# The last image of a ternary convolution: another order of products, residuals and row pieces

## The edit

In the last image TensorE multiplies A0 A1 B0 B1 A2 B2 A3 B3 in place of A0 to A3 and then B0 to B3 (a letter is a product, a number a bank). VectorE adds the residual in four pieces (half 0 even and odd, half 1 even and odd) in place of two, in the order even, odd, and writes `y` of the second half bank by bank for even rows too. SyncE waits for both row kinds of bank 2 ahead of the bank 2 store, and for both of bank 3 ahead of the last.

```diff
@@ store_last
-                    sp.wait_ge(even_done, img.half(1, 1, 1))
-                    sp.wait_ge(last_rows_done, p + 1)
+                    for of in last_rows_done:
+                        sp.wait_ge(of, p + 1)
                     sp.dma_start(to[:, 2 * COLS:cut], y[:, 2 * COLS:cut]).then_inc(y_stored[img.buf][1], 16)
+                    sp.wait_ge(even_done, img.half(1, 1, 1))
                     sp.wait_ge(odd_done, img.half(1, 1, 1))
@@ add_last_residual
-                    rows = x_sb[img.buf][:].rearrange("p (b r o) w -> p b r o w", b=BANKS, o=2)[:, :, :, odd, :]
-                    nc.vector.tensor_tensor(t[:], t[:], rows, ALU.add).then_inc(last_residual, 1)
+                    b = slice(2 * h, 2 * h + 2)
+                    rows = x_sb[img.buf][:].rearrange("p (b r o) w -> p b r o w", b=BANKS, o=2)[:, b, :, odd, :]
+                    nc.vector.tensor_tensor(t[:, b], t[:, b], rows, ALU.add).then_inc(last_residual, 1)
@@ last_output_rows
-                        dve.wait_ge(last_bank_done, p + 1)
+                        dve.wait_ge(last_bank_done[odd], p + 1)
...
-                    dve.wait_ge(last_residual, 2 * p + (1 if odd else 2))
+                    dve.wait_ge(last_residual, 4 * p + 2 * (b0 // 2) + odd + 1)
@@ emit of VectorE, last image
-                        add_last_residual(now, ODD)
-                        add_last_residual(now, EVEN)
+                        for odd in (EVEN, ODD):
+                            add_last_residual(now, 0, odd)
                         last_output_rows(now, 0, 2, EVEN, even_done)
-                        last_output_rows(now, 2, 4, EVEN, even_done)
                         last_output_rows(now, 0, 2, ODD, odd_done)
-                        last_output_rows(now, 2, 3, ODD, last_rows_done)
+                        for odd in (EVEN, ODD):
+                            add_last_residual(now, 1, odd)
+                        last_output_rows(now, 2, 3, EVEN, last_rows_done[EVEN])
+                        last_output_rows(now, 2, 3, ODD, last_rows_done[ODD])
+                        last_output_rows(now, 3, 4, EVEN, even_done)
                         last_output_rows(now, 3, 4, ODD, odd_done)
@@ emit of TensorE
-                        for b in range(BANKS):
-                            multiply(now, A, b)
+                        multiply(now, A, 0)
+                        multiply(now, A, 1)
+                        if nxt:
+                            multiply(now, A, 2)
+                            multiply(now, A, 3)
                         pe.wait_ge(lo_ready[B], now.count(plus=1))
                         pe.wait_ge(d_ready, now.count(plus=1))
...
                         multiply(now, B, 0)
                         multiply(now, B, 1)
-                        multiply(now, B, 2, done=None if nxt else last_bank_done)
+                        if not nxt:
+                            multiply(now, A, 2, done=last_bank_done[EVEN])
+                        multiply(now, B, 2, done=None if nxt else last_bank_done[ODD])
+                        if not nxt:
+                            multiply(now, A, 3)
```

More of the change, by code:

```diff
@@ L148, in conv_preact_kernel @@
         half_residual_added = sem("half_residual_added")
-        last_bank_done = sem("last_bank_done")
-        last_rows_done = sem("last_rows_done")
+        last_bank_done = [sem(f"last_bank_done{j}") for j in (EVEN, ODD)]
+        last_rows_done = [sem(f"last_rows_done{j}") for j in (EVEN, ODD)]
         last_rows_stored = sem("last_rows_stored")
@@ L254, in store_last @@
                     cut = 2 * COLS + 2 * BANK_COLS
+                    for of in last_rows_done:
+                        sp.wait_ge(of, p + 1)
+                    sp.dma_start(to[:, 2 * COLS:cut], y[:, 2 * COLS:cut]).then_inc(y_stored[img.buf][1], 16)
                     sp.wait_ge(even_done, img.half(1, 1, 1))
-                    sp.wait_ge(last_rows_done, p + 1)
-                    sp.dma_start(to[:, 2 * COLS:cut], y[:, 2 * COLS:cut]).then_inc(y_stored[img.buf][1], 16)
                     sp.wait_ge(odd_done, img.half(1, 1, 1))
@@ L642, in add_half_residual, with add_last_residual @@
                     nc.vector.tensor_tensor(y, y, x, ALU.add).then_inc(half_residual_added, 1)
-                def add_last_residual(img, odd):
+                def add_last_residual(img, h, odd):
                     if p:
```

## What the kernel has to compute

```python
# x: (32, 128, 56, 56) float32
g = x.reshape(B_, 32, C_ // 32, H_, W_)          # group norm over 32 groups, no affine
m, s = mean(g), var(g)                           # per image and group
v = ((g - m) / sqrt(s + 1e-5)).reshape(x.shape)
wq = ternary(weight)                             # +Wp[0], -Wn[0] or 0, by a threshold
out = conv3x3(v, wq, padding=1) + bias
return x + out
```

## Where the time went without the edit

| what | us |
|---|---|
| time, median of 3 (561.44 to 563.65) | 561.8 |
| span of the profiled execution | 559.9 |
| TensorE busy (matmul) | 530.8 (95%) |
| VectorE busy | 540.4 (97%) |
| ScalarE busy | 508.4 (91%) |
| GpSimd busy | 159.9 (29%) |

### Its profile

The page is one execution under the profiler, slowest core; times in us unless marked ns, Lnnn a source line. Parts: engine busy times, 40 slices in busy tenths (PEclk is TensorE's granted clock), DMA queues, the critical chain, the costliest instruction groups (busy, mean ns, idle before and its releaser), DMA issues.

```text
span 559.9 us, 9357 instructions
## 1 busy us (share of the span) xinstructions
PE 530.8 (95%) x3233; PEld 319.8 (57%) x3233; DVE 540.4 (97%) x507; ACT 508.4 (91%) x485; POOL 159.9 (29%) x105
## 2 busy tenths in 40 slices
PE   1898999999999999999999999999999999999994
PEld 0554565565656556555655655565565556556552
DVE  4998999999999999999999999999999999999995
ACT  4899999999999999999999999999999999999850
POOL 2021333312333321233332133333213333212330
PEclk9999999999999999999999999999999999999998
DMA  8539899999999999999999999999999999997765
GB/s 284 217 116 236 251 293 290 289 262 270 323 274 323 302 275 284 289 292 295 312 300 262 288 300 291 294 302 301 286 296 274 293 311 309 278 275 184 174 174 235
DMA packets 27960, 152.63 MB, mean 273 GB/s; under 512 B 3488, under 2 KB 3488, under 8 KB 27936
## 3 DMA queue, kind: packets, MB, share of 16 engines
q1 hardware_dynamic: 18576, 102.77, 48.5%
q0 software_dynamic: 8784, 48.98, 45.0%
q10 hardware_dynamic: 576, 0.59, 0.3%
HBM read 100.94 MB, written 51.38 MB: 272 GB/s over the span
## 4 chain that ended last, share of the span: by engine, by line
PE 46%; DVE 30%; issue 19%; ACT 2%; DMA 1%; DVEq 1%; ACTq 0%
PE odd_rows L786 23%; PE even_rows L786 22%; DVE parts L617 15%; DVE y L632 9%; DVE plane L583 1%; DMA x<-in_x_dram 1%; DVE newton L606 1%; DVE norm_scale L612 1%; ACT junk L440 1%; DVEq L158 0%; DVE neg_var L595 0%; DVE rstd L601 0%; PE odd_rows L777 0%; ACT junk L408 0%; PE odd_rows L772 0%
## 5 line engine op out<-in xcount | busy, mean ns | idle before, releaser
L786 PE MATMUL odd_rows<-parts,w_lhsT 128*128 128x385 f16 (+1 forms) x1536 | 266.1, 330 | 3.4 <-DVE parts L617 3.1
L786 PE MATMUL even_rows<-parts,w_lhsT 128*128 128x385 f16 (+1 forms) x1536 | 265.6, 330 | 2.9 <-DVE parts L617 1.9
L617 DVE SCALAR_TENSOR_TENSOR parts<-plane,norm_scale,parts 128x1568 f16<-128x1568 f32 x127 | 233.8, 1844 | 1.8 <-ACT parts L394 1.8
L331 POOL TENSOR_TENSOR plane<-x 128x1512 f32<-128x1512 f32 x31 | 105.8, 3413 | 374.3 <-DVE parts L617 374.3
L786 PEld LDWEIGHTS even_rows<-parts,w_lhsT 128*128 128x128 f16 x1536 | 150.1, 98 | 108.3 <-DVE parts L617 2.6
L394 ACT ACTIVATE parts<-plane,norm_scale 128x1568 f16<-128x1568 f32 x127 | 199.8, 1596 | 9.7 <-ACT plane L434 5.2
L786 PEld LDWEIGHTS odd_rows<-parts,w_lhsT 128*128 128x128 f16 x1536 | 147.9, 99 | 102.7 <-DVE parts L617 4.4
L440 ACT ACTIVATE junk<-x,negmean 128x3136 f16<-128x3136 f32 x32 | 92.9, 2904 | 0.1
L400 ACT ACTIVATE junk<-x 128x3136 f16<-128x3136 f32 x31 | 87.0, 2806 | 0.0
L632 DVE SCALAR_TENSOR_TENSOR y<-even_rows,out_scale,d_sb 128x784 f32<-128x784 f32 x62 | 63.7, 1027 | 0.0
L632 DVE SCALAR_TENSOR_TENSOR y<-odd_rows,out_scale,c_sb 128x784 f32<-128x784 f32 x62 | 63.6, 1026 | 0.0
(11 more groups left out here) (66 smaller groups left out, 111.3 us busy)
## 6 DMA issues: line engine op xcount, KB each, us to landing
x<-in_x_dram SPq DMA_DIRECT2D x64, 784.0 KB, 11.1
out_dram<-y SPq DMA_DIRECT2D x63, 784.0 KB, 5.5
y<-in_x_dram POOLq DMA_DIRECT2D x61, 784.0 KB, 12.1
out_dram<-y SPq DMA_DIRECT2D x2, 392.0 KB, 4.7
y<-in_L_conv_weight_dram ACTq DMA_DIRECT2D x1, 576.0 KB, 6.6
wp_sb<-in_L_conv_Wp_dram ACTq DMA_DIRECT2D x1, 0.5 KB, 7.6
wn_sb<-in_L_conv_Wn_dram ACTq DMA_DIRECT2D x1, 0.5 KB, 8.0
bias_sb<-in_L_conv_bias_dram ACTq DMA_DIRECT2D x1, 0.5 KB, 7.7
```

The source lines that it names most:

```text
L331: nc.gpsimd.tensor_tensor(plane[B][:, 0:PAIRS - 1, :], even[:, 0:PAIRS - 1, :], even[:, 1:, :], ALU.subtract).then_inc(plane_ready[B], 1)
L617: nc.vector.scalar_tensor_tensor(part(img, j, LO), plane[j][:], norm_scale[:, b_slice(img)], part(img, j, HI), ALU.mult, ALU.subtract).the ...
L786: ins = nc.tensor.matmul(product_ps(odd, b, b + 1)[:, 0, :, to:to + n], w_lhsT[:, prod, kw, :], part(img, prod, which)[:, b * BANK_ROWS:(b ...
```

## Expected

The prediction took the last image's late first-half store, slow next issue and full DMA engines to set the end, not VectorE. An unchanged last issue landing 0 to 1 us earlier summed to -0.4 us: 561.4 us, range 560.4 to 562.5.

## Timing with the edit

About level: a run takes 0.16% less time than it did.

The changed kernel took 561.0 us, the median of 14 runs (560.7 to 562.69); the kernel before took 562.1 us beside it, the median of 14 runs (560.7 to 563.65). The ratio is 0.9984, with a 95% interval of 0.9976 to 0.9992. Of 562.1 us that is 0.9 us less, with an interval of 0.4 to 1.3 us: a small gain, and a real one. (The two medians lie 1.1 us apart.)

A forecast was written before the change was run, and what follows sets the result against it.

The forecast's parts named there:

- the change acts only in the last 14 us: Last image: only the last 14 us count; the late first-half store and slow next issue, not VectorE's last piece, set the end.
- VectorE would idle 0.8 us for ScalarE's copy of `d_sb`: VectorE, last image: the even residual waits for ScalarE's copy ending at 546.54 us, some 0.8 us idle after the half residual.
- the first half would be stored at about 550.4 us: SyncE, last image: after four half residuals and two outputs the first half is stored at about 550.4 us, 1.9 us earlier.
- four bank pieces would bring VectorE's end to 554.2 to 554.6 us: VectorE, second half of last image: four pieces of about 0.6 us, ending at 554.2 to 554.6 us, 1 us later.
- TensorE would end within 0.3 us of before: TensorE, last image: same products, B0 waits for the copy just as A1 ends, so the end stays within 0.3 us.
- the bank stores would meet no backlog: DMA engines, last image: the first half's 2.1 us transfer is over by about 553.2 us, so bank stores meet no backlog.
- The forecast's way to the other side: Last store: VectorE's later end plus a slow bank 2 issue delay it to 555.2 us, giving 562.5 us.
- the last store would be issued at 554.3 to 554.7 us: Last store: issued at 554.3 to 554.7 us, as before, with only its own 1.0 us of data, landing 0 to 1 us earlier.
- in sum 0.4 us: Whole kernel: the predicted net gain, -0.4 us, giving a forecast of 561.4 us.

## Afterwards

### Why the prediction was right, and where its sum was short

The main cause of the outcome: the first half of the last image is stored 1.9 us earlier (issued at 550.35 us in place of 552.26), so its transfer is all but over before the bank stores' data move, and the last store no longer stands behind a backlog. With that one store held back to 553.0 us and nothing else altered, the kernel took 562.64 us in place of 561.0, although VectorE's end and the last issue stayed where they were (counted from the start of the last image): the last store then took 5.6 us to land in place of 4.3.

Point by point:

- That the change acts only in the last 14 us, and that there the store path, not VectorE's last piece, set the end. Right: VectorE ended 0.7 us later than before (554.18 against 553.48 us), and yet the kernel became faster.
- That VectorE would idle 0.8 us for ScalarE's copy of `d_sb`. Right: 0.79 us. With the residual pieces in the order odd, even, which takes this wait away, the time was 560.51 us, 0.5 us less. So some of the gain was lost by this order, but VectorE ended only 0.3 us earlier, as 0.20 us came back as a wait for TensorE and 0.18 us in each half as an output that reads what VectorE wrote just ahead of it.
- That the first half would be stored at about 550.4 us. Right: 550.35 us.
- That four bank pieces would bring VectorE's end to 554.2 to 554.6 us. Just below the lower edge: 554.18 us, since pieces of 0.61 us start every 0.53 us, one overlapping the next, and were counted at about 0.6 us each.
- That TensorE would end within 0.3 us of before. Right: 552.79 against 552.82 us. The new order of products costs nothing and is needed: without it the kernel took 563.05 us, as VectorE waited 1.48 us for the product of the odd rows' bank 1.
- That the bank stores would meet no backlog. Right: the DMA engines were busy for 0.15 of the microsecond from 553 to 554, and the bank 2 issue took 0.33 us in place of 1.66. The forecast's way to the other side, a slow bank 2 issue that pushes the last store to 555.2 us and the time to 562.5 us, didn't happen.
- That the last store would be issued at 554.3 to 554.7 us and land 0 to 1 us earlier, in sum 0.4 us. The direction and the trace agree (issued at 554.26 us, landed at 558.6 in place of 559.1 us), but the sum was under-sized: 0.9 us measured, with an interval of 0.4 to 1.3 us. The term that was too small is the last store's. Of the step, the two profiled executions account for 0.5 us, 0.25 us from the issue and 0.3 us from the way to landing. The remaining 0.4 us has two sides. The profiled execution of the kernel before was a quick one: time and span lie 1.6 to 1.8 us apart in the other runs, so its span of 559.9 us stands for about 561.6 us, 0.5 us below its median, while the changed kernel's profiled execution took 561.03 us, its median. And of the 16 completion times that the trace keeps for each store, 13 of the last store's came 0.9 us earlier, of which its latest completion kept 0.5 us. How late the latest one comes, 1.5 to 2.4 us behind the 13th in the profiled executions of all six kernels, no run controlled, so what sets it stays open.

The time fell inside the range, but that says little: 560.4 to 562.5 us also held the time of the kernel before, 562.1 us. The 0.4 us was taken off 561.8 us, the median of 3 runs; beside the changed kernel the same kernel had 562.1 us. What bears the mechanism out are the steps above and the run with the store held back.

On the way to landing the Trainium skill has a rule: the page "DMA: Bandwidth & Descriptors", section "Anatomy of one DMA", fits a transfer issued from GpSimd as about 2.0 us fixed, most of it the receipt of the last write, plus the bytes at 436 GB/s. By that rule a 392 KB store takes an estimated 2.9 us. The bank 2 store of the changed kernel, which was issued from SyncE, landed in 3.3 us, near it; the last one took 4.3 us, and 5.6 us with the backlog. So the traces agree with it only as a lower bound for the whole landing: 13 of the last store's 16 completions were there after 2.4 us, and the latest one made it 4.3.

### What to carry to other kernels

At the end of a kernel ask not only when the last rows are ready but how many bytes still wait for the DMA engines at that moment. Bringing the first half of the last output out 1.9 us earlier was worth more than the 0.7 us by which the last rows came later. Such a change has two halves, when the rows are produced and when they are stored. With TensorE's old order of products alone put back (563.05 us), or with the first half's store alone held back (562.64 us), the kernel is no faster than it was. The finer pieces of VectorE were not undone by themselves, so what they are worth alone isn't shown.

### What the runs showed of the hardware

A store's issue on SyncE is not always short. A bank 2 store (392 KB) issued about 0.5 us behind the 784 KB of the first half took 0.98, 1.66 and 1.83 us to issue, in three kernels, and the last store behind it 0.65, 0.45 and 1.48 us. The same bank 2 store took 0.33 us where the first half had gone out 2.8 us ahead or earlier. But a store just ahead is not enough to make an issue slow: in the changed kernel, the two stores of 784 KB for the image before the last went out 0.4 us apart and took 0.33 and 0.43 us:

```profile
L245 SPq DMA_DIRECT2D out_dram<-y x2: 332/382/432, 545.5 to 545.9; - x2
```

What makes the difference stays open. Nor need a slow issue cost anything: the 0.98 us ended before the last rows were ready.

The transfer of the last image's 1.6 MB ran at 383 to 405 GB/s in the full microseconds (a share of 0.95 or more) of the kernels before and after. A thin tail stayed behind it: in the changed kernel the windows after 557 us show 19 and 8 GB/s, and the last store landed only at 558.6 us:

```profile
557.00:558.00 1.00, 0.00 (x0) 0.00 (x0) 0.00 (x0) 0.00 (x0) 0.00 (x0) 0.58 0.05 19
558.00:559.00 1.00, 0.00 (x0) 0.00 (x0) 0.00 (x0) 0.00 (x0) 0.00 (x0) 0.50 0.02 8
```

The trace's packets tell what moves there. From 557 to 558 us it is six packets of 3136 bytes, the size of one partition's row piece in a bank store, one every 0.12 us: the rest of the last store. The last store does wait for them, as its latest completion follows at 558.55 us. From 558 to 559 us it is one packet of 8192 bytes of an instruction queue, which is no part of the store. Packets of the instruction queues also move while the stores do; one of 16384 bytes, from 556.38 us, took 1.2 us. Whether they hold the late part of the store up is not shown.
